# Two attention layers on one core: the maximum steps between images of the second layer, in pairs

**Profiler page.** The page is one execution under the profiler, slowest core; times in us unless marked ns, Lnnn a source line. Parts: engine busy times, 40 slices in busy tenths (PEclk is TensorE's granted clock), DMA queues, the critical chain, the costliest instruction groups (busy, mean ns, idle before and its releaser), DMA issues.

```text
span 4199.0 us, 60536 instructions
## 1 busy us (share of the span) xinstructions
PE 4109.8 (98%) x21312; PEld 2340.8 (56%) x21312; DVE 2471.8 (59%) x3102; ACT 1639.3 (39%) x2069; POOL 2409.9 (57%) x1162
## 2 busy tenths in 40 slices
PE   8999999999999999999999999999999999999999
PEld 5555555555555555555455555555555555555554
DVE  5665666656666566666666556465564646546554
ACT  3434524345243452434434335143451424424243
POOL 2746827468274582745636558374673736737375
PEclk9999999999999999999999999999999999999999
DMA  2011010110101101011110110101001010010101
GB/s 82 21 33 40 21 51 21 31 42 21 51 21 31 42 21 51 21 31 56 38 58 23 36 36 21 51 21 43 29 21 52 20 56 26 16 51 16 51 1 36
DMA packets 108766, 145.48 MB, mean 35 GB/s; under 512 B 6848, under 2 KB 72512, under 8 KB 108224
## 3 DMA queue, kind: packets, MB, share of 16 engines
q1 hardware_dynamic: 108480, 141.51, 10.7%
HBM read 107.93 MB, written 33.55 MB: 34 GB/s over the span
## 4 chain that ended last, share of the span: by engine, by line
PE 91%; DVE 3%; ACT 2%; issue 2%; POOL 1%; DMA 1%; ACTq 0%; SPq 0%; DVEq 0%; POOLq 0%
PE acc_ps L507 21%; PE scores_ps L478 15%; PE work_ps L393 14%; PE scores_ps L534 11%; PE scores_ps L435 8%; PE max_ps L448 8%; PE scores_ps L485 5%; PE scores_ps L393 3%; PE work_ps L515 3%; PE work_ps L460 2%; DVE xn L802 1%; DVE half_max L835 1%; ACT x_in L638 1%; ACT e L668 1%; PE work_ps L541 1%
## 5 line engine op out<-in xcount | busy, mean ns | idle before, releaser
L1030 POOL TENSOR_TENSOR e_sum<-e_sum,e 128x1024 f32<-128x1024 f32 x768 | 1869.9, 2435 | 338.3 <-ACT e L668 297.0
L835 DVE TENSOR_REDUCE half_max<-max_ps 128x2 f32<-128x1024 f32 x1024 | 1252.6, 1223 | 875.0 <-PE max_ps L448 858.5
L668 ACT ACTIVATE e<-scores_ps 128x1024 f32<-128x1024 f32 x1024 | 997.1, 1022 | 735.7 <-PE scores_ps L485 719.4
L507 PE MATMUL acc_ps<-e,v 128*64 128x512 f32 x4096 | 993.5, 606 | 0.0
L1027 POOL TENSOR_TENSOR e_sum<-e 128x1024 f32<-128x1024 f32 x128 | 306.9, 2397 | 947.1 <-ACT e L668 947.1
L393 PE MATMUL work_ps<-xn,wqk 128*128 128x512 f32 x2496 | 639.2, 404 | 10.0 <-DVE xn L802 9.9
L393 PEld LDWEIGHTS work_ps<-xn,wqk 128*128 128x128 f32 x2496 | 455.1, 189 | 188.0 <-issue 88.6
L448 PE MATMUL max_ps<-k_high,q_high 64*128 64x512 f32 x2048 | 472.0, 456 | 55.0 <-issue 32.6
L507 PEld LDWEIGHTS acc_ps<-e,v 128*64 128x64 f32 x4096 | 248.8, 136 | 466.0 <-issue 442.2
L848 DVE RECIPROCAL inv_sum<-inv_sum 128x128 f32<-128x128 f32 x512 | 450.8, 919 | 59.3 <-ACT inv_sum L680 59.3
L448 PEld LDWEIGHTS max_ps<-k_high,q_high 64*128 64x128 f32 x2048 | 193.1, 184 | 469.1 <-issue 299.2
(11 more groups left out here) (88 smaller groups left out, 3087.2 us busy)
## 6 DMA issues: line engine op xcount, KB each, us to landing
x_in<-middle SPq DMA_DIRECT2D x64, 512.0 KB, 3.4
x_in<-in_x SPq DMA_DIRECT2D x56, 512.0 KB, 3.6
x_res<-in_x SPq DMA_DIRECT2D x64, 256.0 KB, 3.0
middle<-y_out SPq DMA_DIRECT2D x64, 256.0 KB, 2.4
x_res<-middle SPq DMA_DIRECT2D x64, 256.0 KB, 3.2
out<-y_out SPq DMA_DIRECT2D x64, 256.0 KB, 2.0
heads_out<-in_x SPq DMA_DIRECT2D x4, 512.0 KB, 7.0
wo<-in_wo SPq DMA_DIRECT2D x2, 1024.0 KB, 8.2
```

The costliest lines, as they stand in the source:

```text
L507: mm = pe.matmul(acc_ps[OWN[head], :], v[:, jt, at:at + D], e[:, jt % RING, head, :], start=jt == 0, stop=jt == KT - 1)
L668: nc.scalar.activation(e[:, jt % RING, :, :], scores_ps[:, 2 * (jt % 2):2 * (jt % 2) + 2, :], ACT.Exp)\
L835: nc.vector.tensor_reduce(half_max[:, half, it, :], max_ps[:, :, :], AX_X, ALU.max, negate=True)\
L1030: nc.gpsimd.tensor_tensor(total, total, new, ALU.add).then_inc(sum_done.sem, 1)
```

**Old kernel.**

| | before |
|---|---|
| time, median of 3 | 4201.69 us (4200.37 to 4202.09) |
| the profiled execution | 4200.79 us, span 4199.0 us |
| TensorE (PE) busy | 4109.8 us, 98% |
| VectorE (DVE) busy | 2471.8 us, 59% |
| GpSimd (POOL) busy | 2409.9 us, 57% |
| ScalarE (ACT) busy | 1639.3 us, 39% |
| chain that ended last | PE 91%, DVE 3%, ACT 2%, issue 2%, POOL 1%, DMA 1% |
| of it `acc_ps` L507 / `max_ps` L448 | 21% / 8% |
| mean granted TensorE clock | 0.994 of full |

**Reference program.**

```python
# layer 0
xn = group_norm(x)                              # 32 groups, to tokens [B, 1024, 512]
q, k, v = xn @ wq.T + bq, xn @ wk.T + bk, xn @ wv.T + bv     # 8 heads of 64
probs = softmax(einsum('bhid,bhjd->bhij', q * 64**-0.25, k))
ctx = einsum('bhij,bhjd->bhid', probs, v)
x = layer_norm(ctx @ wo.T + bo) + x
# layer 1
xn = group_norm(x)
q, k, v = split(einsum('oc,bct->bot', qkv_w, xn) + qkv_b)
probs = softmax(einsum('bhdt,bhds->bhts', q, k) * 64**-0.5)
x = einsum('oc,bct->bot', proj_w, attn(probs, v)) + proj_b + x
```

**Modification.** In the gaps between images of the second layer, the steps of turns n and n + 1 (n even) stand together behind the output tile of turn n, on TensorE and on VectorE. The odd step of a pair writes `acc_ps` and `work_ps`, which are now declared as one tensor of two banks. It waits for one reduction less than before, and the first odd step waits until the last context and the last sum of the image have been taken from these two banks. The first layer keeps its order.

```diff
         scores_ps = psum("scores_ps", [P, 4, HALF])
         max_ps = psum("max_ps", [P, 2, HALF])
-        acc_ps = psum("acc_ps", [P, HALF])
-
-        work_ps = psum("work_ps", [P, HALF])
+
+        acc_work = psum("acc_work", [P, 2, HALF])
+        acc_ps, work_ps = acc_work[:, 0, :], acc_work[:, 1, :]
...
+        def max_place(u, m, pairs):
+
+            return acc_work if pairs and u == 0 and m % 2 else max_ps
...
-            def max_step(i, u, m):
+            def max_step(i, u, m, pairs=False):
...
-                pe.wait_ge(max_done.sem, max_done.at(i, MAXES * u + m))
+
+                pe.wait_ge(max_done.sem, max_done.at(i, MAXES * u + max(m - pairs, 0)))
+                if pairs and m == 1:
+                    pe.wait_ge(ctx_raw.sem, ctx_raw.at(i, 0))
+                    pe.wait_ge(l_taken.sem, l_taken.at(i, 0))
                 for head in range(2):
-                    mm = pe.matmul(max_ps[:, head, :], q_high[OWN[head], u % 2, columns_of(it)],
+                    mm = pe.matmul(max_place(u, m, pairs)[:, head, :], q_high[OWN[head], u % 2, columns_of(it)],
...
                     out_tile(i, layer, n, more)
                     if more:
-                        max_step(i + 1, 0, n)
+                        if layer == 0:
+                            max_step(i + 1, 0, n)
+                        elif n % 2 == 0:
+                            max_step(i + 1, 0, n, pairs=True)
+                            max_step(i + 1, 0, n + 1, pairs=True)
...
-            def row_max(i, u, m):
+            def row_max(i, u, m, pairs=False):
...
-                nc.vector.tensor_reduce(half_max[:, half, it, :], max_ps[:, :, :], AX_X, ALU.max, negate=True)\
+                nc.vector.tensor_reduce(half_max[:, half, it, :], max_place(u, m, pairs)[:, :, :], AX_X, ALU.max, negate=True)\
...
                     if more and n < MAXES:
-                        row_max(i + 1, 0, n)
+                        if layer == 0:
+                            row_max(i + 1, 0, n)
+                        elif n % 2 == 0:
+                            row_max(i + 1, 0, n, pairs=True)
+                            row_max(i + 1, 0, n + 1, pairs=True)
```

**Forecast.** TensorE alone was taken to set the pace in the second layer's gaps. Savings of 28 x 0.19 = 5.3 us on paired steps, with perhaps 1 us from value tiles, gave 4196.0 us, range 4192.0 to 4199.5 us.

**Outcome.** Change in run time: -0.32%.

The changed kernel takes 4188.51 us (median of 7, 4179.04 to 4190.61) beside 4200.37 us for the kernel before in the same comparison: 11.9 us less, ratio 0.9968 (0.9956 to 0.998).

The account below looks back on a forecast made before the run.

Parts of the forecast that it names:

- What bounds the gap: Between images of the second layer: TensorE alone sets the pace; VectorE has 2.65 us of work per 6.85 us turn and follows.
- The second step of a pair: Second-layer gaps: a maximum step behind its like takes 0.24 us, not 0.43 us; 28 pairs save 5.3 us.
- the value tiles kept at 2.99 us: Value tiles behind a pair or directly behind an output tile stay at 2.99 us, with perhaps 1 us gained in all.
- a gain over 0.2%: Whole kernel: would need 8.4 us, more than the forecast sum has; chance 0.10.
- Banks and waits: Second step's two banks are empty in time; otherwise some 0.5 us at each of 28 pairs, 4211 us (slower by over 0.2%: 0.04).

**Why the prediction missed on size, and what made the kernel faster.**

**The main cause.** The kernel is faster because TensorE passes less often between products over 64 rows (the maximum steps) and products over all 128 (output and value tiles): four times each way in a gap, where it was eight. The first gap between images of the second layer took 55.13 us from its first output tile to its last value tile and now takes 53.43 us; the seven gaps together are 12.2 us shorter. With the two steps of each pair parted by three products of the value tile, all else as changed, the gap went back to 55.07 us. With single steps that multiply all 128 rows, so that there is no passing at all, it was 53.45 us without any pair. (These two kernels took 4195.18 and 4192.83 us as a whole, beside 4199.22 us for the kernel before; what lies outside the gaps in them is told below.) The median fell by 11.9 us (4200.37 to 4188.51 us). That this nearly equals the gaps' 12.2 us is in part luck, since two smaller terms outside the gaps work against each other.

**What bounds the gap: right.** The forecast said that TensorE alone sets the pace there and that VectorE follows. After the change TensorE's records still lie end to end in the gap, and VectorE's two maxima in a row make nobody wait.

**The second step of a pair: right in size.** It was to cost 0.24 us in place of 0.43 us, 5.3 us over 28 pairs. It costs 0.23 to 0.24 us, and the 28 of them bring 28 x 0.195 = 5.5 us.

**The step that failed: the value tiles kept at 2.99 us.** The forecast kept the value tile "that now follows an output tile directly" at its old 2.99 us and allowed some 0.04 us, 1 us in all. It takes 2.73 us. The forecast counted the passage from the full array to the halves (0.20 us) and left out the passage back, which costs a value tile up to 0.26 us; the pair saves both. In the first three odd turns this is 0.26 us each and in the last 0.18 us (2.95 to 2.77 us), 0.96 us in a gap and 6.7 us over seven. With the 5.5 us of the steps that makes 12.2 us, and the seven gaps measured directly give 12.2 us as well. The value tile right behind a pair stayed at 2.94 to 2.99 us, as the forecast had it. So the forecast of 4196.0 us, 5.7 us below the 4201.69 us it started from, held about half of the gain, and its range ended at 4192.0 us, above the 4188.5 us measured. It gave a gain over 0.2% one chance in ten; 0.32% was measured. A row of the chain before pointed that way: the last value tile of a gap, which follows transposes over all 128 rows, took 2.73 us, against 2.95 to 2.99 us for the same twelve products behind a maximum step.

**Banks and waits: right that they hold nothing up, and they bring nothing measurable.** With the odd steps in the second pair of banks but each in its own turn, the kernel took 4199.86 us beside 4199.22 us before (ratio 0.9991 to 1.0009).

**A smaller term that the forecast lacked: the pause before the next image.** Between the last value tile of a gap and the first product of the next image TensorE waits for nothing that the profile shows. The six pauses of the second layer, summed (us in total, times, longest), in the kernel before, then in the changed one:

```profile
PE max_ps L448 <- issue: 14.3, 6, 2.6
```

```profile
PE max_ps L456 <- issue: 12.0, 6, 2.7
```

They are 14.7 us in the kernel that only moves the odd steps to the second pair of banks, and 14.9 us in the one whose single steps multiply all 128 rows, but 11.5 us with the pair parted and 11.9 us in a second profile of the changed kernel. The three short sums belong to the executions in which VectorE is done early with the last maxima. Its last maximum operation ends 4.4 us before the end of the last value tile in the kernel before and 5.0 us after the change:

```profile
2429.00 0.17 DVE L841 TENSOR_REDUCE neg_max<-half_max 128x8 f32<-128x16 f32 x1
```

```profile
2425.97 0.17 DVE L853 TENSOR_REDUCE neg_max<-half_max 128x8 f32<-128x16 f32 x1
```

From there to the next image's first product it is 6.5 to 7.0 us before and 6.5 to 7.7 us after. Each image is a turn of a loop, and this would fit a TensorE that can go on to the loop's next turn only once its last wait on VectorE is met. That is argued and not shown: it rests on six profiles with six pauses each, single pauses overlap (2.0 to 3.0 us where VectorE is late, 1.5 to 2.7 us where it is early), and no run moved this one operation alone. The loading of code for the loop's next turn is a rival that no run tests: in the kernel before, the instruction queue moved a packet between 2432.0 and 2433.5 us, just ahead of a pause, and whose code it was is not known. The difference is 2.3 us in the profiled pair.

**What then blurs the sum: the clock.** The gaps and the pauses together would be 14.5 us, and the median fell by 11.9 us. In some images the granted clock falls from 2.4 to 1.2 GHz shortly after TensorE has begun again behind the pause; in the third image of the second layer after the change it is 0.50 of full from 2942.5 to 2945.5 us, after a pause of 2.69 us and about 0.6 us of work. The first 12 us of such an image have a mean of 0.86 to 0.88. What it costs can be read from first output tile to first output tile, less gap and pause: after the change 254.25 - 53.44 - 1.96 = 198.85 us for the second image and 256.35 - 53.27 - 2.69 = 200.39 us for the third, where the clock fell. In all six profiles the 18 images without a fall have 198.8 to 198.9 us, and the 18 with one 200.1 to 200.6 us, so a fall costs 1.2 to 1.8 us, 1.5 us in the mean. The length of the pause doesn't settle it: falls came behind pauses of 1.65 to 2.69 us, and none behind one of 2.98 us.

Of six image starts this befell three in the profiled execution before, two after the change, five in the second profile of the changed kernel, one with the banks alone, one with the pair parted, and all six in the kernel whose single steps multiply all 128 rows. The profiled executions before and after differ by 15.6 us, against 12.2 us from the gaps, 2.3 us from the pauses and about 1.5 us for one fall less. The two profiles of the changed kernel, spans of 4183.4 and 4188.0 us, differ by 4.6 us, with three falls more in the longer one. The changed kernel's four executions with a mean granted clock of 0.993 took 4188.51 to 4190.61 us, its two with 0.996 took 4179.04 and 4181.76 us.

The kernel with single steps over all 128 rows saved 7 x 1.68 = 11.8 us in its gaps and was only 6.4 us faster by the medians, 5.4 us less. By the images of the two profiles its three more falls are 3.8 us, and its pauses are 0.6 us longer: 4.4 us of the 5.4 us. All its 11 executions had a mean granted clock of 0.992 or 0.993, where 31 of 32 of the kernel before had 0.994 or more. The kernel with the pair parted has 0.4 us less in its gaps and 2.8 us less in its pauses, and its median is 4.0 us lower; its profile has two falls less as well, about 3 us, and is 7.4 us shorter. How often the clock falls in the executions that were not profiled is known only from their mean clocks, so these last sums are estimates. Why one kernel meets the fall more often than another was not settled.

**What to carry to other kernels.**

Before moving a small product beside its like, read both of its borders on the chain: the product itself (alone 0.43 us, beside its like 0.23 us) and the one that follows it (2.99 us, or 2.73 us where the shape stays). Here a change of shape in the array was paid on the way out and on the way back, so count the changes of shape, not the steps. The free banks that allow the pairing brought nothing measurable by themselves.

**What the runs showed that was not expected.**

- The passage back to the full array costs a value tile more (0.22 to 0.26 us: 2.95 to 2.99 us against 2.73 us) than the passage to the halves costs a maximum step (0.20 us), and costs the output tile behind the last pair 0.20 us (3.63 us against 3.43 us). Both vanish where the shape stays, although output and value tiles differ in their data type. The first weight load behind a change of shape starts 0.08 us ahead of its place and not 0.6 us.
- A maximum step of two products over the whole array takes 0.46 us, hardly more than the 0.43 us that it takes with both heads side by side on the halves: for one single step, splitting the array gains 0.03 us and then costs up to 0.26 us in the tile behind it. A form over all rows that still gives the maxima of each head was not tried.
- A gain in the gaps can be hidden by the clock: the kernel whose single steps multiply all 128 rows has gaps as short as the changed kernel's (53.45 and 53.43 us for the first), and its six falls of the clock, where there had been three, stand for 3.8 us of the 5.4 us that do not show in its time.
